# Writing out the group loops of the attention stage of an attention and experts kernel

**Trace summary.** One profiled execution on the slowest core, in us unless ns is written; L12 is line 12 of the kernel. 1 busy time (PEld: TensorE's weight loads), 2 busy tenths in 40 slices (PEclk: granted clock), 3 DMA queues, 4 the chain that ended last, 5 costly groups with the idle time before them and its releaser, 6 DMA issues. The chain is left out here.

```text
span 1811.2 us, 49104 instructions
## 1 busy us (share of the span) xinstructions
PE 1590.7 (88%) x18603; PEld 1117.1 (62%) x18604; DVE 1007.6 (56%) x2573; ACT 358.0 (20%) x771; POOL 853.5 (47%) x984
## 2 busy tenths in 40 slices
PE   3999999898989999998989899999981989888886
PEld 2676676676766667766666666666660555555454
DVE  4666565565656566656656565656564333333387
ACT  1121111111111112111111111111110444444211
POOL 4444444544444445444445444544452444444455
PEclk9999999998989899999999899999995999999998
DMA  4000000000000000000000000000002222222343
GB/s 169 2 20 11 23 11 23 14 20 14 19 14 19 14 21 30 11 23 11 23 14 20 14 19 16 22 27 11 23 12 85 56 65 63 62 65 62 97 160 137
DMA packets 58002, 68.72 MB, mean 38 GB/s; under 512 B 10177, under 2 KB 42307, under 8 KB 57569
## 3 DMA queue, kind: packets, MB, share of 16 engines
q1 hardware_dynamic: 49344, 48.79, 8.9%
q0 software_dynamic: 8480, 17.13, 2.9%
HBM read 37.74 MB, written 28.66 MB: 37 GB/s over the span
## 5 line engine op out<-in xcount | busy, mean ns | idle before, releaser
L450 POOL TENSOR_TENSOR qd<-q_sb,q_decay 128x512 f32<-128x512 f32 (+3 forms) x516 | 428.9, 861 | 493.6 <-ACT q_sb L398 480.2
L398 ACT ACTIVATE q_sb<-ps_qg,bq_sb 128x512 f32<-128x512 f32 x129 | 88.6, 687 | 833.9 <-PE ps_qg L239 833.9
L996 POOL DMA_INDIRECT y_dram<-ye,xs x136 | 133.6, 982 | 178.8 <-DVE ye L985 159.6
L248 PEld LDWEIGHTS ps_kv<-wv_sb,xnT 128*128 128x128 f32 x1032 | 128.0, 195 | 138.0 <-DVE kd L575 137.4
L747 DVE TENSOR_TENSOR att<-ps_a,mask 128x512 int32<-128x512 int32 x256 | 164.6, 684 | 55.3 <-PE ps_a L265 53.7
L248 PE MATMUL ps_kv<-wv_sb,xnT 128*128 128x128 f32 x1032 | 148.8, 288 | 47.1 <-DVE kd L575 47.1
L758 DVE SCALAR_TENSOR_TENSOR state<-state,pw,ps_s 64x256 f32<-64x256 f32 x256 | 122.5, 478 | 109.3 <-PE ps_s L283 107.4
L502 POOL DMA_INDIRECT xs_dram<-erows,slot x128 | 125.7, 982 | 120.6 <-DVE erows L678 82.6
L587 DVE TENSOR_TENSOR v_sb<-ps_kv,bv_sb 128x512 f32<-128x512 f32 x129 | 89.2, 691 | 165.6 <-PE ps_kv L248 165.6
L239 PE MATMUL ps_qg<-xnT,wq_sb 128*128 128x512 f32 x258 | 154.9, 684 | 2.3 <-issue 2.3
L265 PE MATMUL ps_a<-qd,kd 64*32 64x32 f32 (+3 forms) x8192 | 151.0, 247 | 5.6 <-issue 5.6
(11 more groups left out here) (173 smaller groups left out, 2182.6 us busy)
## 6 DMA issues: line engine op xcount, KB each, us to landing
xs<-xs_dram SPq DMA_DIRECT2D x144, 66.0 KB, 1.8
state<-y_dram SPq DMA_DIRECT2D x16, 512.0 KB, 3.7
x_in<-x SPq DMA_DIRECT2D x17, 256.0 KB, 2.7
x_res<-x SPq DMA_DIRECT2D x16, 256.0 KB, 2.8
x_dram<-erows SPq DMA_DIRECT2D x16, 256.0 KB, 2.6
kbar<-x_dram SPq DMA_DIRECT2D x16, 256.0 KB, 3.9
out<-v_sb SPq DMA_DIRECT2D x16, 256.0 KB, 2.0
xs_dram<-pad SPq DMA_DIRECT2D x39, 66.0 KB, 1.9
```

Of the source, the lines that this page charges most:

```text
L248: last = pe.matmul(ps_kv[:, b, :], xnT[:, b, :], wv_sb[:, p, :], start=True, stop=True)
L450: last = pool.tensor_tensor(qd[a][:, u], q_sb[:, u, :, BL * a:P], decay, ALU.mult)
L996: pool.indirect_dma_start(out=y_dram, out_offset=bass.IndirectOffsetOnAxis(xs[:, v, P:P + 1].bitcast(U32), 0), in_=ye[:, v, :], in_offset= ...
```

**Old kernel.**

| what | value |
|---|---|
| time, median of 3 runs | 1805.13 us (1804.28 to 1807.75) |
| the profiled execution | 1813.35 us, its span 1811.2 us |
| instructions in the span | 49104 |
| TensorE matmul, busy | 1590.7 us (88%) |
| VectorE, GpSimd, ScalarE, busy | 1007.6, 853.5, 358.0 us |
| TensorE idle before `ps_kv<-wv_sb,xnT` (L248), until VectorE's kd | 47.1 us |
| queue that carries instructions | 2.70 MB, 0.6% of 16 DMA engines |
| 45 to 130 us (group 0 and the start of group 1) | matmul busy 82.67 us, x1180, granted clock 1.00 |
| 130 to 215 us | matmul busy 77.79 us, x1062, granted clock 0.94 |
| 470 to 1360 us | matmul busy 821.71 us, x11336, granted clock 0.95 |
| 1360 to 1811 us (the other two stages) | matmul busy 357.03 us, granted clock 0.92 |

**Task.**

```python
# attention: 16 heads of 64; alpha = sigmoid(alpha_logit), per head and key feature
xn = layer_norm(x, gamma, beta)
Q, K, V = xn @ WQ.T + bQ, xn @ WK.T + bK, xn @ WV.T + bV
gate = silu(xn @ Wg.T + bg)
for t in range(T):                       # a scan over the tokens, per sequence and head
    h = alpha * h + outer(K[t], V[t])
    o[t] = Q[t] @ h
x = layer_norm(x + x + (o * gate) @ WO.T + bO)
# experts: one shared, and the best 2 of 8 for each token
shared = (silu(x @ sw1) * (x @ sw2)) @ sw3
w, idx = top_k(softmax(x @ rw + rb), 2)
w = w / sum(w)
routed = sum over k of w[k] * ((silu(x @ ew1[idx[k]]) * (x @ ew2[idx[k]])) @ ew3[idx[k]])
out = layer_norm(x + shared + routed)
```

**Modification.** In the first stage each loop of an engine over the groups (`Fori`, which the engine executes with a register and a branch) becomes a Python loop, so every group stands in the engine's program as instructions of its own. The group number is then a Python integer: each wait compares with a constant instead of a register's value, and the addresses that depend on it are constants. What is computed, the order of the work and the semaphores are the same. The loops of the other two stages stay.

```diff
@@ -206,7 +206,7 @@  (SyncE)
             group(0)
-            with sp.Fori(1, G - 1) as g:
+            for g in range(1, G - 1):
                 group(g)
             residual(G - 1)
@@ -375,7 +375,7 @@  (TensorE)
             group(0, 0, first=True)
             for half in range(HALVES):
-                with pe.Fori(half * CH + (half == 0), half * CH + CH) as g:
+                for g in range(half * CH + (half == 0), half * CH + CH):
                     group(half, g)
@@ -427,7 +427,7 @@  (ScalarE)
             group(0, first=True)
-            with act.Fori(1, G) as g:
+            for g in range(1, G):
                 group(g)
@@ -526,7 +526,7 @@  (GpSimd)
             group(0, first=True)
-            with pool.Fori(1, G) as g:
+            for g in range(1, G):
                 group(g)
@@ -815,7 +815,7 @@  (VectorE)
                 if half == 0:
                     group(0, half, first=True)
-                with dve.Fori(half * CH + (half == 0), half * CH + CH) as g:
+                for g in range(half * CH + (half == 0), half * CH + CH):
                     group(g, half)
```

**Effect.** New time over old: 0.9685, so faster.

The changed kernel took 1750.57 us (median of 4 runs, 1749.44 to 1751.48), the kernel before 1806.44 us in the same comparison (4 runs, 1804.28 to 1812.32). The ratio is 0.9685, 95% interval 0.9661 to 0.9710: faster by 56 us. That is the forecast direction, but only two thirds of the forecast 84 us, and outside the range of 1703 to 1745 us.

What follows compares the result with a forecast made beforehand. TensorE was taken to set the first stage's time, busy 77 to 82 us of every 85. From 1805 us, 13 back edges of 6.5 us (84 us) were subtracted, giving 1721 us, with 1703 to 1745 us as the range.

Steps and rivals of the forecast that it cites:

- the forecast 84 us: First stage, TensorE's loops over the groups: 13 back edges (6 + 7) at 6.5 us each, all saved by writing out.
- a mis-sized back edge: TensorE's loop turn from group 1 to 2: 2.73 + 3.75 = 6.5 us more than from group 0 to 1.
- constant waits: Waits in the first stage: constants should give little, since matmuls within a group already follow each other without a gap.
- the second step: TensorE from pair 0 to pair 1 after a back edge: 11.63 us against 7.88, so 3.75 us, including a lower clock.
- The straight crossing that served as the measure: Written-out group 0 into the first iteration: TensorE's two steps take 10.69 and 7.88 us, the control for a back edge.
- GpSimd would become the limit: First stage: less comes back if GpSimd's scatter, or the kd chain, limits behind an earlier TensorE; no size given.
- the other wait: TensorE's wait for VectorE's kd, once a group: work that the change leaves, so it was left in the sum.
- The way to a slower kernel: First-run code arrives late in 15 groups, two 6.5 us stalls each: 195 us lost, about 1916 us; chance of slower 0.03.

**Why the prediction was wrong: right mechanism, a mis-sized back edge, and a cost that reappeared behind another wait.**

**The main cause.** The kernel became 56 us faster (1806.44 to 1750.57 us) because TensorE, which sets the time of the first stage, no longer stalls when its loop over the groups turns back, and no longer runs slower behind that stall. With only TensorE's loops written out the kernel took 1750.64 us, all of the gain; with the four other engines' written out and TensorE's kept it took 1808.73 us beside 1810.98 us of the kernel before, none of it. The trace named it: before, TensorE idled 41.1 us in 14 waits released by "issue", 13 of them at the back edges, and ahead of the same matmuls the changed kernel idles 9.6 us in 15 waits. The idle time is only half of it. From the transposes of kd in a group's last pair to those of the next group's second pair (a "crossing", two steps), TensorE at the 13 edges lost 38.0 us less to idling and 32.6 us less to matmuls at a lower granted clock, such as 0.72 in the step behind the first edge's stall, which ran at 1.00 in the changed kernel.

**It is the branch back, not the register waits.** The prediction expected little from constant waits in place of waits on registers, and that holds. With TensorE's loops by two groups, so 5 back edges instead of 13 and nearly all waits still on registers, the kernel took 1768.08 us where the kernel before took 1810.98. The instruction queue agrees: 165 packets with 13 edges, 149 with 5, 138 with none, so about two packets of 16.4 KB are read for each edge and not in straight code. That the stall is the time of such a read is the reading that fits best; no run shows the read and the stall tied one to one. The Trainium skill, "Advanced Engine Details and Errata", section Control Flow Timing, gives a compare-and-branch about 108 ns. By that figure the branch itself would be the least of a back edge, whose stall measures about 3 us; no run here times the branch alone. The section ISA Cache of the same page of the Trainium skill has instructions held in lines of 16 KB, which the 16.4 KB packets agree with.

**The step that failed: one back edge was taken for all 13.** The prediction measured the edge from group 1 to 2 at 6.5 us above a straight crossing (25.05 us against 18.57) and multiplied by 13 to 84 us. The six edges of the first loop were like it, 25.43 us on average and 6.9 above 18.57. The seven of the second loop were 23.59, only 5.0 above. Over the 13 that is 76.3 us, not 84. The stall itself is alike in both loops (the first step takes 13.5 us in each); the difference is in the second step, 11.94 against 10.04 us. Half of it is a second stall, in the score matmuls, at each edge of the first loop and none of the second (5.6 us in 6 waits, 0.9 us each); the other half is matmuls at a lower granted clock, 11.0 us busy against 10.0. At the edge that was measured, too, 1.18 of the 3.75 us that the prediction put on the second step were this second stall. Why the second loop has none is open: in four other kernels that keep such loops of TensorE's it was again at every edge of the first and at none of the second.

**The straight crossing that served as the measure was too cheap.** It was sized at 18.57 us, from group 0, written out, into group 1. In the changed kernel the 13 crossings take 19.00 us. That is 0.43 x 13 = 5.6 us, and 0.4 us more at the two crossings that were straight before: 70.2 us are left. About half of the 0.43 us was there before: the straight crossing into group 8 took 18.77 us. The rest comes with the written-out form. Where TensorE's waits were on registers a straight crossing between later groups took 18.76 to 18.79 us, and with constants 18.99 to 19.02, in the changed kernel and in the one with only TensorE's loops written out. The prediction had feared that GpSimd would become the limit. It did not: the profile puts the idle time down to GpSimd's qd, but qd is done 0.37 us after TensorE's last matmul in both kernels, and TensorE then starts 0.06 us behind it before and 0.25 us behind it in the changed kernel. So the constant waits go with a cost of about 0.2 us a group; why, no run here shows.

**The clock cost came back behind the other wait.** Once a group, in the sixth of its pairs (pair 5), TensorE waits 3.0 us for VectorE's kd. The prediction left this wait out of its account as unchanged. Its idle time is: 47.1 us before and after. What follows it is not. A wait of 3.01 us left the clock up in 5 of 15 groups before (the eight matmuls that multiply by the state took 1.14 us, at a granted clock of 1.00) and in none after the change (1.71 to 2.06 us, 2.05 us at 0.51 in group 1), so pair 5's steps grew from 206.1 to 214.2 us in sum: 8.1 us given back, and 62.4 left over the stage. Other kernels line up the same way: the clock stayed up in 5 and 7 of 15 groups in two more with 13 edges, in 2 with 5 edges, and in none with only TensorE's loops written out. The test: with the normalisation of x moved behind the kd that it had delayed, so that the kd waits sum to 5 us instead of 47, writing out the loops is worth 67 us (1747.59 to 1680.34), where it is 56 to 60 us with the wait, and pair 5's steps differ by 1.1 us in the other direction. The Trainium skill, "TensorE: Matmul & The Clock Gate", section Part 1: The HAM clock gate, has a clock of two levels, 1.2 and 2.4 GHz, set by how busy the engine has lately been; 2.05 against 1.14 us for the same matmuls agrees with the two levels. Why the same wait lowers the clock in one kernel each time and in the other only in some groups, no run here shows.

**What is left is the profiled execution.** The two profiled executions are 61.5 us apart in span (1811.2 and 1749.7), the medians 55.9. The kernel before varied from 1804.28 to 1812.32 us in that comparison, and its profiled execution, 1813.35 us, was above all of its timed ones. An edge cost read in it is too dear for the median. The kernel with all engines but TensorE written out has the same 13 edges, and its profiled execution took 1806.19 us: there they sum to 310.5 us where the kernel before shows 317.7, and the stage is 54.8 us longer than the changed kernel's. The whole chain: 84.2, less 7.9 for the cheaper edges, 6.0 for the dearer straight crossing, 8.1 behind the kd wait, with 0.3 us gained elsewhere gives 62.4 us (rounding included); the median shows 56.

**The way to a slower kernel did not come.** Late arrival of code that runs for the first time, in groups that also move rows by DMA, was feared at 195 us. In the changed kernel TensorE has no issue wait in any of these groups, and the two instruction queues carried 178 packets in both kernels.

**What to carry to other kernels.**

Look at what the engine that sets the time waits for at each back edge: an idle time released by "issue" at the loop's first instruction, once an iteration, is what writing out (or two iterations to a turn) takes away, and on engines off the critical path a loop may stay, as it did here on the other four (1750.64 us with their loops, 1750.57 us without). Before multiplying one edge by their number, measure several in each loop: here six cost 6.9 us and seven 5.0 us, and one sample put the gain 8 us too high. Split an edge into idle time and slower matmuls, since at these 13 edges the second was nearly as large (32.6 us beside 38.0). When the profile names an engine behind a short wait, compare when that engine was done: here it was no later than before. And treat an idle time of TensorE that the change leaves alone as two costs, the gap and the lower clock behind it: the second can change though the first does not.

**What the runs showed of the hardware that was not expected.**

- The 32 `nop` instructions written into TensorE's program left no trace in the profile: 49104 instructions with and without them.
- The lower clock behind a 3.01 us gap is not a fixed price: pair 5's step took 12.5, 14.1 or 15.6 us in the kernel before, behind the same gap, at a mean granted clock of 1.00, 0.88 or 0.78.
- A straight crossing between groups took 18.76 to 18.79 us where TensorE's waits were on registers and 18.99 to 19.02 us where they were constants (the changed kernel and the one with only TensorE's loops written out), with the awaited GpSimd result 0.37 us behind the last matmul in both.
- A small move of other work was worth as much as the change: normalising x behind the gated product instead of ahead of kd took 61 us off the kernel before, 15 waits of 3.0 us and the clock behind them, and with both the kernel took 1680.34 us.
